# FFN stage of a transformer block: the output products of a batch's seventh piece run ahead of the next batch's first products

**Trace summary.** The page is one execution under the profiler, slowest core; times in us unless marked ns, Lnnn a source line. Parts: engine busy times, 40 slices in busy tenths (PEclk is TensorE's granted clock), DMA queues, the critical chain, the costliest instruction groups (busy, mean ns, idle before and its releaser), DMA issues.

```text
span 3130.2 us, 80389 instructions
## 1 busy us (share of the span) xinstructions
PE 3029.4 (97%) x25636; PEld 2889.7 (92%) x25636; DVE 2427.2 (78%) x5850; ACT 2473.3 (79%) x8153; POOL 2205.0 (70%) x2692
## 2 busy tenths in 40 slices
PE   7999999999999999999999999999999999999998
PEld 6999999999899999999899999999899999999877
DVE  6888888855888888864888888873788888883577
ACT  6888888977888888876788888886788888996655
POOL 6777767777777767777777766777777776778311
PEclk9999999999999999999999999999999999999999
DMA  2000011101000001101100001110100001111200
GB/s 101 20 8 13 7 31 31 32 24 40 21 13 7 14 18 38 32 24 33 35 7 13 13 13 30 39 24 28 40 14 8 12 14 29 32 36 42 69 14 14
DMA packets 94390, 81.15 MB, mean 26 GB/s; under 512 B 76720, under 2 KB 80816, under 8 KB 94128
## 3 DMA queue, kind: packets, MB, share of 16 engines
q1 hardware_dynamic: 92400, 76.23, 8.9%
q10 hardware_dynamic: 1728, 1.61, 0.2%
HBM read 55.26 MB, written 2.10 MB: 18 GB/s over the span
## 4 chain that ended last, share of the span: by engine, by line
PE 71%; ACT 11%; issue 7%; DVE 5%; POOL 4%; DMA 1%; ACTq 0%; POOLq 0%; SPq 0%; DVEq 0%
PE sc L572 7%; PE pj L264 6%; PE pt L555 5%; PE pj L265 5%; PE pj L266 5%; PE po L264 4%; PE po L265 4%; PE po L266 4%; PE pt L963 3%; PE pv L264 3%; PE pv L266 3%; PE pv L265 3%; PE sc L266 3%; PE sc L264 3%; PE sc L265 3%
## 5 line engine op out<-in xcount | busy, mean ns | idle before, releaser
L809 POOL TENSOR_TENSOR prob<-prob,rsum 128x512 f32<-128x512 f32 x512 | 536.3, 1048 | 371.7 <-DVE rsum L716 370.3
L652 ACT ACTIVATE prob<-sc,nmax 128x256 f32<-128x256 f32 x1024 | 478.0, 477 | 189.5 <-DVE nmax L711 189.4
L720 DVE TENSOR_TENSOR ptl<-pt,pth 128x512 fp32r<-128x512 f32 x512 | 352.6, 689 | 135.0 <-ACT pth L638 127.0
L798 POOL TENSOR_TENSOR otl<-otr,oth 128x256 fp32r<-128x256 f32 x512 | 378.8, 740 | 40.1
L793 POOL TENSOR_TENSOR oth<-otr,ones 128x256 fp32r<-128x256 f32 x512 | 342.9, 670 | 51.6 <-DVE otr L730 44.0
L711 DVE TENSOR_REDUCE nmax<-sc 128x2 f32<-128x512 f32 x512 | 350.9, 686 | 22.8 <-PE sc L572 14.5
L638 ACT ACTIVATE pth<-pt 128x512 fp32r<-128x512 f32 x512 | 306.8, 599 | 74.8 <-PE pt L555 68.4
L1047 ACT ACTIVATE prob<-sc,nmax 128x77 f32<-128x77 f32 x1024 | 319.1, 324 | 18.2 <-DVE nmax L1098 10.7
L264 PE MATMUL pj<-hTh,w0h 128*128 128x256 f32 x1024 | 315.6, 308 | 6.1 <-DVE hTl L371 3.3
L555 PE MATMUL pt<-ident,prob 128*128 128x128 f32 x2048 | 310.6, 274 | 7.6 <-POOL prob L809 6.5
L1158 POOL TENSOR_TENSOR prob<-prob,rsum 128x308 f32<-128x308 f32 x256 | 179.6, 702 | 194.0 <-DVE rsum L1093 193.4
(11 more groups left out here) (306 smaller groups left out, 12351.8 us busy)
## 6 DMA issues: line engine op xcount, KB each, us to landing
staged<-in_wts SPq DMA_DIRECT2D x82, 512.0 KB, 3.6
kbk<-w0h SPq DMA_DIRECT2D x192, 39.0 KB, 2.0
kbk<-w0l SPq DMA_DIRECT2D x192, 39.0 KB, 2.0
landed<-in_wts SPq DMA_DIRECT2D x13, 512.0 KB, 6.0
kbk<-w1h SPq DMA_DIRECT2D x64, 39.0 KB, 2.0
kbk<-w1l SPq DMA_DIRECT2D x64, 39.0 KB, 2.0
out_y<-otr SPq DMA_DIRECT2D x8, 256.0 KB, 2.1
xres<-in_x SPq DMA_DIRECT2D x1, 1536.0 KB, 10.0
```

Of the source, the lines that this page charges most:

```text
L652: last = act.activation(prob[:, j, q * S:(q + 1) * S], sc[j][:, q * S:(q + 1) * S], ACT.Exp, bias=nmax[:, j, q:q + 1], accum_out=psums[:, ...
L720: dve.tensor_tensor(ptl[:, j, :], pt[j][:, :], f(pth[:, j, :]), ALU.subtract).then_inc(a_pl, 1)
L798: pool.tensor_tensor(otl[:, m, :], otr[:, m, :], f(oth[:, m, :]), ALU.subtract)\
L809: pool.tensor_tensor(v, v, rsum[:, j, 0:2].unsqueeze(2).to_broadcast([P, 2, S]), ALU.mult).then_inc(a_nm, 1)
```

**Old kernel.**

| what | value |
| --- | --- |
| median of the runs | 3132.02 us |
| profiled execution, its own time | 3132.06 us |
| its span in the trace | 3130.2 us |
| granted TensorE clock, mean | 0.998 |
| PE busy | 3029.4 us (97%) |
| ACT busy | 2473.3 us (79%) |
| DVE busy | 2427.2 us (78%) |
| POOL busy | 2205.0 us (70%) |
| chain that ended last: PE, ACT, issue, DVE, POOL | 71%, 11%, 7%, 5%, 4% |

**Computes.**

```python
for i in range(4):
    ...                                   # self-attention, then cross-attention
    h = _ln(x, ln3_g[i], ln3_b[i])        # x: (8, 256, 256)
    ff = jax.nn.gelu(h @ w_ff1[i] + b_ff1[i], approximate=False) @ w_ff2[i] + b_ff2[i]
    x = ff + x                            # w_ff1: (256, 1024), w_ff2: (1024, 256)
```

**Patch.** In slot 0 TensorE makes the output products of piece 5 and of piece 6 of the batch before, both ahead of the new batch's F0; slot 1 makes none. The order at a batch's start becomes P4 P5 P6, then F0 F1 F2 P7 F3 P0 F4 P1, then the transposes. The same holds in the two slots behind the last batch of a layer, where the next layer's first self-attention products (`a_qk_pe`) stand in the place of F0. No instruction is added or removed, and the other engines' programs are unchanged.

```diff
-            def project():
-                mm_, i, bank = (m - 3) % 8, (m - 3) % 4, c_bank(a.b - (m < 3))
-                pe.wait_ge(c_gw, N(3))
+            def project(k=3):
+                mm_, i, bank = (m - k) % 8, (m - k) % 4, c_bank(a.b - (m < k))
+                pe.wait_ge(c_gw, N(k))
...
             projects = old(3) and (new or m - 3 < 0)
             if projects and m == 0:
                 project()
+                project(2)
...
             if b0:
                 b_out_pe(pe, b0, m, "tail")
-            if projects and m > 0:
+            if projects and m > 1:
                 project()
```

**Effect.** About level: a run takes 0.16% more time than it did.

| | before | after |
| --- | --- | --- |
| median of 22 runs each | 3132.02 us | 3137.15 us |
| ratio, 95% interval | | 1.0016 (1.001 to 1.0022) |
| profiled execution, its own time | 3132.06 us | 3135.38 us |
| its span | 3130.2 us | 3133.5 us |
| PE busy | 3029.4 us | 3024.0 us |

The account below looks back on a forecast made before the run. It took TensorE to bound the kernel in the FFN stage. Losses of 1.4 us in three layers and 0.3 in the last, 4.5 in all, less if the overlap costs less, led to 3134.5 us, range 3128 to 3139.

Parts of the forecast that it names:

- a gap of 0.33 us: At each FFN batch's start TensorE idles while F0 waits for hTl; moving P6 there fills the 0.33 us.
- predicted 0.49: At a batch's start, P6 ahead of F0 makes F0 start 0.49 us later than before.
- The overlap: GpSimd's low part of piece 3 lies over the normalisation, which then takes 1.55 us against 1.15.
- The strongest case against: Normalisation keeps 1.15 us, transposes don't wait: 0.28 us at 25 starts less 2.1 us at layers' ends, 3127 us.
- the forecast of the sign: Whole kernel: chances 0.08 for faster by over 0.2%, 0.79 for within 0.2%, 0.13 for slower by over 0.2%.
- The sum: Per layer 0.49 us at the second batch, 0.11 for each of six more, plus last-batch and layer-end losses; 4.5 in all.
- predicted at 12.39 us: Steady FFN batch: 6.14 us from F0 to the transposes plus 6.25, 12.39 us against 12.28 before.
- the delay of F0 isn't won back there: In a layer's last batch transposes already waited 0.60 us for the chain, so F0's delay stays lost.
- predicted 0.3: Behind a layer's last batch, P6 ahead of the next layer's first products puts these 0.3 us later.

**Why the prediction was right.**

**Direction and size.** The prediction said 3134.5 us, in a range of 3128 to 3139, a slowdown within 0.2%. It was 3137.15 us, 5.1 us and 0.16% above before.

**The main cause.** Moving the output products of piece 6 ahead of F0 (the next batch's first products) fills a gap of 0.33 us at each batch's start, as was said. But it makes F0 0.48 us later (predicted 0.49), and from F0 hangs a chain through four engines, gelu, high and low parts, root, normalisation, that makes the batch after it ready for TensorE's transposes. TensorE has one product less to do on the way there and arrives at 5.76 us after F0. The chain ends at 6.13 us, and the transposes start at 6.19. A batch takes 12.43 us in place of 12.28. With GpSimd taking the root 0.9 us earlier, ahead of one low part, beside the same change, the loss of 5 us became a gain: 3123.82 us against 3132.69 us before, with batches 11.95 us apart. The same earlier root without the change took 3130.37 us, so it is the change that made the wait.

**The overlap.** The prediction said that GpSimd's low part of piece 3 would come to lie beside the second half of the normalisation and lengthen it from 1.15 to about 1.55 us. It measured 1.56. With that low part made on VectorE instead, behind the normalisation, the normalisation took 1.14 us, the wait went, and the kernel took 3125.51 us. The Trainium skill, "GPSIMD Engine Reference", section 1 "Specifications", says that GpSimd shares its SBUF interfaces with VectorE and contends with VectorE instructions in a two-port performance mode or with two SBUF inputs. By that rule, the trace agrees: 403 ns for the instruction by itself, about 820 ns beside GpSimd. The normalisation reads one tensor, so the rule would need the two-port mode; which mode it ran in no run here shows.

**The strongest case against.** The prediction's case for a gain was that the normalisation keeps its 1.15 us and the transposes don't wait, for a time of 3127 us. The run without the overlap made that case on the chip; it took 3125.51 us. So the forecast of the sign hung on these 0.4 us.

**The size.** The sum had 1.4 us for each of three layers and 0.3 for the last, 4.5 in all, which added to 3132.02 is 3136.5 us. The forecast of 3134.5 took 2 us off that in case the overlap should cost less. No row stood behind this, and the overlap cost all of its 0.4 us: the sum was nearer to the 3137.15 us measured than the forecast. From one layer's first hTl subtraction to the next layer's, the three layers took 1.46, 1.63 and 1.64 us longer. The rest, from the last layer's to the end of the span, took 0.28 us longer, as predicted. A steady batch was predicted at 12.39 us and measured 12.43, because the transposes start 6.19 us after F0 and not 6.14; that is 0.04 us for each of six batches in a layer. In a layer's last batch, where the transposes had already waited 0.60 us, the wait rose to 1.32: the delay of F0 isn't won back there, as predicted. The next layer's first scores came 0.32 us later behind it, predicted 0.3.

**What to carry to other kernels.**

Before filling a wait at one point of an in-order queue, ask what the work behind it starts on the other engines and what waits for the end of that: here the filler moved 0.72 us of work from between the start of a chain and its consumer, and the consumer had only 0.76 us of slack (6.57 against 5.81). A filler and a shorter chain belong together: the earlier root was worth about 2 us alone, the filler minus 5, both together 9. Look too at what comes to run side by side once the order changes, since that can lengthen the very link that had just enough room.

**What the runs showed of the hardware.**

- A VectorE `tensor_scalar` over 128x256 float32 from SBUF to SBUF took 403 ns alone and 815 to 825 ns beside a GpSimd `tensor_tensor` on SBUF that had started just before it and took 0.74 us. GpSimd's two instructions took 0.74 and 0.79 us.
- That is no factor of two. In the pairs read here the VectorE instruction ended 0.14 to 0.15 us after the GpSimd one, whatever that one's length. In the batch shown above, 699.61 + 0.82 = 700.43 against 699.54 + 0.74 = 700.28. In an attention stage of the kernel before it met a GpSimd instruction of 1.33 us. Of the pair's two durations, 418 and 1366 ns, the second lay beside it, and it ended at 39.33 us against 39.18:

```profile
37.62 1.71 DVE L337 TENSOR_SCALAR norm<-xres,mv,rstd 128x256 f32<-128x256 f32 x2
...
37.85 1.33 POOL L460 TENSOR_TENSOR w0l<-staged,w0h 128x512 fp32r<-128x512 f32 x1
```

```profile
L337 DVE TENSOR_SCALAR norm<-xres,mv,rstd x2: 418/892/1366, 37.6 to 38.0; 128x256 f32<-128x256 f32 x2
```

- GpSimd can be the one that is held up, and not every VectorE instruction does it. Its low part of a 128x512 weight tile took 1.29 us with VectorE quiet (735.45 us in the kernel before) and 1.74 us (695.18) beside the hTl subtraction and the statistics (both on SBUF); no row separates the two. The residual, which reads PSUM, ran beside GpSimd's low part of piece 1 (698.12 and 697.90 us with the change), which stayed at 0.74 us.
- After a wait TensorE lost more than the wait: before the change the second matmul of F0 came 0.22 us after the first in place of 0.12, and after it the four transposes took 0.66 us in place of 0.60. In the run without the overlap they took 0.65 us although they didn't wait: their weight load started only 0.01 us ahead of them (700.76 and 700.77), where before the change it started 0.10 us ahead (690.01 and 690.11).
